# GpSimd's first read terms before the last step of the rotation, and other work in other places, in a macaron layer

**Profiler page.** The page is one execution under the profiler, slowest core; times in us unless marked ns, Lnnn a source line. Parts: engine busy times, 40 slices in busy tenths (PEclk is TensorE's granted clock), DMA queues, the critical chain, the costliest instruction groups (busy, mean ns, idle before and its releaser), DMA issues.

```text
span 1104.5 us, 19431 instructions
## 1 busy us (share of the span) xinstructions
PE 834.5 (76%) x5216; PEld 685.5 (62%) x5217; DVE 808.9 (73%) x1944; ACT 479.9 (43%) x868; POOL 682.1 (62%) x789
## 2 busy tenths in 40 slices
PE   6169999999696976389846986550262689999993
PEld 6168999999543534244444445350242689999993
DVE  4675555556758999899898989898965755665565
ACT  2564444444357426524473546420115644444441
POOL 0307777766108985498959996798710067777752
PEclk9998999999896985659766986655555789999997
DMA  9201111112300000000000000000007011111135
GB/s 374 83 3 49 46 48 48 48 43 81 129 0 39 19 1 1 1 19 1 1 1 1 1 0 1 0 1 0 1 0 305 1 49 48 45 47 48 48 77 207
DMA packets 16216, 52.82 MB, mean 48 GB/s; under 512 B 5464, under 2 KB 5856, under 8 KB 15392
## 3 DMA queue, kind: packets, MB, share of 16 engines
q1 hardware_dynamic: 7072, 33.57, 8.0%
q0 software_dynamic: 9088, 18.63, 6.0%
HBM read 35.53 MB, written 16.65 MB: 47 GB/s over the span
## 4 chain that ended last, share of the span: by engine, by line
PE 46%; DVE 20%; POOL 20%; ACT 8%; issue 4%; DMA 0%; DVEq 0%; POOLq 0%; SPq 0%; ACTq 0%; PEldq 0%
PE gate_up_ps L569 23%; PE xt_eo_ps L579 12%; POOL arena L1825 4%; DVE arena L1582 3%; PE turn L630 3%; DVE gate_up_ps L1627 2%; ACT arena L808 2%; DVE arena L1621 2%; PE turn L527 2%; POOL arena L1875 2%; DVE arena L1608 2%; PE turn L508 2%; DVE xt_eo_ps L1618 2%; PE xt_eo_ps L556 1%; POOL arena L1828 1%
## 5 line engine op out<-in xcount | busy, mean ns | idle before, releaser
L569 PE MATMUL gate_up_ps<-arena 128*128 128x128 f32 x2272 | 280.0, 277 | 0.0
L569 PEld LDWEIGHTS gate_up_ps<-arena 128*128 128x128 f32 x2272 | 268.1, 194 | 0.0
L1764 POOL DMA_INDIRECT arena<-xn_dram,token_of x142 | 140.0, 986 | 147.8 <-DVE token_of L1341 103.5
L1780 POOL DMA_INDIRECT y_dram<-arena,dest_of x142 | 145.2, 1023 | 92.2 <-issue 51.5
L851 ACT ACTIVATE arena<-gate_up_ps 128x512 f32<-128x512 f32 x142 | 84.9, 598 | 167.7 <-PE gate_up_ps L569 167.7
L579 PE MATMUL xt_eo_ps<-arena 128*128 x1136 | 150.2, 275 | 1.3 <-DVE arena L1378 1.3
L579 PEld LDWEIGHTS xt_eo_ps<-arena 128*128 128x128 f32 x1136 | 138.2, 192 | 1.7 <-issue 1.7
L1369 DVE TENSOR_TENSOR arena<-arena,gate_up_ps 128x512 f32<-128x512 f32 x142 | 97.5, 687 | 53.2 <-ACT arena L851 32.4
L1385 DVE COPY arena<-arena 128x512 f32 x142 | 61.4, 432 | 78.2 <-issue 77.3
L857 ACT ACTIVATE arena<-arena 128x512 f32 x142 | 89.6, 631 | 58.0 <-PE gate_up_ps L569 56.6
L1912 POOL TENSOR_TENSOR arena<-states,arena 128x512 f32<-128x512 f32 x64 | 81.6, 1274 | 45.2 <-ACT arena L1119 34.9
(11 more groups left out here) (269 smaller groups left out, 1526.0 us busy)
## 6 DMA issues: line engine op xcount, KB each, us to landing
arena<-y_dram SPq DMA_DIRECT2D x16, 512.0 KB, 4.2
xn_dram<-arena SPq DMA_DIRECT2D x10, 512.0 KB, 3.2
arena<-gate_wt SPq DMA_DIRECT2D x2, 2048.0 KB, 10.4
arena<-up_wt SPq DMA_DIRECT2D x2, 2048.0 KB, 15.0
arena<-down_wt SPq DMA_DIRECT2D x2, 2048.0 KB, 20.1
arena<-xn_dram,token_of POOLq DMA_INDIRECT x142, 2.6
y_dram<-arena,dest_of POOLq DMA_INDIRECT x142, 2.3
X<-hidden SPq DMA_DIRECT2D x4, 512.0 KB, 6.2
```

Of the source, the lines that this page charges most:

```text
L569: last = pe.matmul(ps[:, k % 2, c * P:(c + 1) * P], weights[:, k % 2, c * P:(c + 1) * P], xsT[:, k % 2, :], start=True, stop=True)
L1764: pool.indirect_dma_start(out=rows[:, k, :], out_offset=None, in_=xn_dram, in_offset=bass.IndirectOffsetOnAxis(ap=token_of[:, j:j + 1], ax ...
L1780: pool.indirect_dma_start(out=y_dram, out_offset=bass.IndirectOffsetOnAxis(ap=dest_of[:, j:j + 1], axis=0), in_=eo[:, j % STORES, :], in_o ...
```

**Timings so far.**

| | before |
|---|---|
| median of 3 runs | 1107.68 us (1106.27 to 1108.98) |
| the profiled execution | 1106.35 us |
| span of its profile | 1104.5 us |
| PE busy | 834.5 us (76%) |
| DVE busy | 808.9 us (73%) |
| POOL busy | 682.1 us (62%) |
| ACT busy | 479.9 us (43%) |
| one attention block, GpSimd's rotation of block 2 to that of block 3 | 580.02 to 695.92 us |

**Computes.**

```python
x = x + 0.5 * ffn(layernorm(x), router_w, gate_w, up_w, down_w)
x = x + attn(layernorm(x), ...)
x = x + 0.5 * ffn(layernorm(x), router_w, gate_w, up_w, down_w)

def ffn(xf):                       # 8 experts of width 512, the two best of each token
    probs = softmax(xf @ router_w.T); topk_p, topk_i = top_k(probs, 2); topk_p /= topk_p.sum(-1)
    for e in range(8):
        out += mask_e * (silu(xf @ gate_w[e].T) * (xf @ up_w[e].T)) @ down_w[e].T * mean_w_e

def step(carry, x):                # over 512 steps, for 8 sequences
    vec, St = carry
    vp = einsum('bpi,pij->bpj', vec.reshape(b, D // 2, 2), W_block)
    rot = stack([x1 * ca - x2 * sa, x1 * sa + x2 * ca])     # x1, x2 = vp[..., 0], vp[..., 1]
    vec_new = u * rot + r * c
    delta = vt - einsum('bhij,bhi->bhj', St, kt)            # 16 heads of 8 x 8
    S_new = at * St + bt * (kt[..., :, None] * delta[..., None, :])
    read = einsum('bhij,bhi->bhj', S_new, qt)
out = (concatenate([rmsnorm(reads), rmsnorm(vec_states)]) @ W_out + b_out) * sigmoid(og_in)
```

**Patch.** GpSimd makes the first 4 of a block's 16 read products ahead of the last step of its rotation, not behind all of it. On ScalarE the sines of the next block go ahead of the norms of the keys, and the inputs of the next rotation ahead of the outputs of this one. On VectorE the elementwise products of the queries go ahead of the wait for the norms of the reads. In the last block, the output's part without memory is computed early, in two banks of `gate_up_ps`; the squares of the reads are taken in two pieces; the block is added to `X` and its moments taken by halves, with the moments of block 2 behind them. In the router, a table of exponentials is asked for early, and ScalarE's 32 normalised tiles are split at other places around the exponentials and the counts (`TILES_BY`). GpSimd's scaling of the weights no longer waits for the normalised rows.

```diff
 LAST_ORDER = (("T", 3), ("L", 3))
+TILES_BY = ((6, 8, 18), (16, 20, 28))
 TURN_USES = 3
...
-                        if phase:
+                        if phase == 0:
+                            pe.wait_ge(x_in[n], 16)
+                        elif n + 1 < NB:
                             pe.wait_ge(att_free, n + 2)
-                        else:
-                            pe.wait_ge(x_in[n], 16)
                         for half in range(2):
+                            if phase and n + 1 == NB:
+                                pe.wait_ge(last_rows, half + 1)
                             pe.wait_ge(turn_free, u + 1)
...
+            def y_without_memory(n, half, to):
+
+                pe.wait_ge(yv_ready, 2 * n + half + 1)
+                pe.matmul(to, ident, yv[:, 4 * half:4 * half + 4, :].rearrange("p b d -> p (b d)"),
+                          start=True, stop=False)
+                pe.matmul(to, ones[0:1, :], over(lc[0:1, L_BOUT:L_BOUT + D], 1, 4), start=False, stop=False)
...
                 u = 0
@@ -701,10 +712,17 @@
...
-                pe.wait_ge(reads_squared, n + 1)
+                y_banks = [bank(U + 9 + half) for half in range(2)]
+                if n + 1 == NB:
+                    y_banks = [gate_up_ps[:, 2 + half, :] for half in range(2)]
+                    pe.wait_ge(states_kept, (len(PARTS) - 1) * (n + 1) + KEPT_CREDIT)
+                    for half in range(2):
+                        y_without_memory(n, half, y_banks[half])
+
                 pe.wait_ge(q_ss_ready, n + 1)
                 pe.wait_ge(turn_free, U + u + 1)
                 pe.matmul(bank(U + u)[:, 0:P], ident, q_ss[:, n % 2, :], start=True, stop=False)
+                pe.wait_ge(reads_squared, n + 1)
                 for j in range(HD):
                     last = pe.matmul(bank(U + u)[:, 0:P], reads_sq[:, j, :], ident, start=False, stop=(j == HD - 1))
...
-                pe.wait_ge(mem_ready, 2 * (n + 1))
                 for half in range(2):
+                    pe.wait_ge(mem_ready, 2 * n + half + 1)
...
                 for half in range(2):
-                    pe.wait_ge(yv_ready, 2 * n + half + 1)
                     pe.wait_ge(turn_free, U + u + 1)
-                    pe.matmul(bank(U + u), ident, yv[:, 4 * half:4 * half + 4, :].rearrange("p b d -> p (b d)"),
-                              start=True, stop=False)
-                    pe.matmul(bank(U + u), ones[0:1, :], over(lc[0:1, L_BOUT:L_BOUT + D], 1, 4), start=False, stop=False)
+                    if n + 1 < NB:
+                        y_without_memory(n, half, y_banks[half])
                     pe.wait_ge(memT_ready, 2 * n + half + 1)
                     for k in range(4):
-                        last = pe.matmul(bank(U + u)[:, k * D:(k + 1) * D], memT[:, 4 * half + k, :],
+                        last = pe.matmul(y_banks[half][:, k * D:(k + 1) * D], memT[:, 4 * half + k, :],
                                          mem_w[:, :], start=False, stop=(k == 3))
                     last.then_inc(turned, 1)
...
             def router(u, phase):
-                normalised_rows(phase, 0, 2)
+                done, by_exps, by_counts = TILES_BY[phase]
+
+                act.activation(router_tmp[:, 0, phase, 0:1], eps_ln, ACT.Exp)
+                normalised_tiles(phase, done, by_exps)
                 act.wait_ge(shifted, 2 * (phase + 1))
                 act.activation(router_tmp[:, 2], router_tmp[:, 1], ACT.Exp).then_inc(exps_ready, 1)
-                normalised_rows(phase, 2, NB)
...
                 act.wait_ge(turned, u + 1)
                 counts = turn[:, u % 2, :].rearrange("p (k m e) -> p k m e", k=2, e=E)
                 by_expert = router_tmp[:, 9].rearrange("p m e -> p (m e)").rearrange("p (e m) -> p e m", e=E)
                 act.activation(by_expert, counts[:, 1].rearrange("p m e -> p e m"), ACT.Copy)
                 act.activation(router_tmp[:, 8], counts[:, 0], ACT.Copy).then_inc(turn_free, 1)
+                normalised_tiles(phase, by_counts, TILES)
...
             def memory_out(n, U, more):
                 u = 4
 
+                t0 = 0
+                if not more:
+                    t0 = PARTS[3] * CK
+                    act.wait_ge(terms_used, READS * n + 3 * CK + 4)
+                    act.activation(reads_sq[:, :, 0:t0], reads[:, 0:t0].rearrange("p t j -> p j t"), ACT.Square)
                 act.wait_ge(reads_ready, n + 1)
-                act.activation(reads_sq, reads.rearrange("p t j -> p j t"), ACT.Square).then_inc(reads_squared, 1)
+                act.activation(reads_sq[:, :, t0:], reads[:, t0:].rearrange("p t j -> p j t"),
+                               ACT.Square).then_inc(reads_squared, 1)
...
+                if not more:
+                    normalised_tiles(1, 0, TILES_BY[1][0])
...
                         query_squares()
                         fold(n + 1)
                         rotation_squares(n)
+                        sin_cos(n + 1)
                         lane_norms(n + 1, ring_of_stage(n + 1))
...
                     rotation_roots(n, ring_of_project(n))
                     keep_states(n, 3)
-                    rotation_out(n, ring_of_project(n))
                     if more:
-                        sin_cos(n + 1)
                         spread(n + 1, 0)
                         spread(n + 1, 1)
+                    rotation_out(n, ring_of_project(n))
                     memory_out(n, ring_of_project(n), more)
...
             scores_of(RING_ROUTER1, 0, FIRST_ORDER[:5])
             root(0, 0)
-            scores_of(RING_ROUTER1 + TURN_USES * 2 + 2, 0, FIRST_ORDER[5:])
+            scores_of(RING_ROUTER1 + TURN_USES * 2 + 2, 0, FIRST_ORDER[5:6])
+            normalised_tiles(0, 0, TILES_BY[0][0])
+            scores_of(RING_ROUTER1 + TURN_USES * 3 + 1, 0, FIRST_ORDER[6:])
             root(1, 0)
             router(RING_PICKS[0], 0)
...
                 else:
-                    rows_moments(3, 1)
                     rows_spreads(1, 1)
...
                     dve.wait_ge(states_kept, kept(n - 1, 4))
                 raw = [by_step(kk_raw[:, d, :]) for d in range(3)]
-                dots(k_t, raw, 1)
+                dot_sums(dot_terms(k_t, raw, 1))
...
-            def query_products(n):
+            def query_raw():
+                return [qk[:, :, 0::CK + 1]] + [by_step(qk_raw[:, d, :]) for d in range(3)]
+
+            def query_terms(n):
 
                 dve.wait_ge(qk_squared, n + 1)
+                return dot_terms(q_t, query_raw(), 0)
+
+            def query_products(n, made):
+
                 at_distance = [qk[:, :, CK * d::CK + 1] for d in range(CK)]
-                raw = [at_distance[0]] + [by_step(qk_raw[:, d, :]) for d in range(3)]
-                dots(q_t, raw, 0)
+                raw = query_raw()
+                dot_sums(made)
...
                 if more:
                     key_products(n + 1)
+                    query_dots = query_terms(n + 1)
...
                     rows_moments(0, 1)
...
                 if more:
-                    query_products(n + 1)
+                    query_products(n + 1, query_dots)
                     solve(n + 1)
                 else:
-                    rows_moments(2, 1)
                     rows_spreads(0, 1)
                     dve.wait_ge(turn_free, HALF_DONE[1] + RING_CREDIT)
                     picks(0, 1)
 
...
                     u = U + 9 + half
                     dve.wait_ge(turned, u + 1)
                     bs = slice(4 * half, 4 * half + 4)
-                    dve.tensor_tensor(ym[:, bs], turn[:, u % 2, :].rearrange("p (b d) -> p b d", d=D),
+                    y_bank = turn[:, u % 2, :] if more else gate_up_ps[:, 2 + half, :]
+                    dve.tensor_tensor(ym[:, bs], y_bank.rearrange("p (b d) -> p b d", d=D),
                                       gates[:, n % 2, bs], ALU.mult).then_inc(y_taken, 1)
+                    if not more:
+                        dve.wait_ge(y_taken, 2 * n + half + 1)
+                        dve.tensor_tensor(xb[:, bs], xb[:, bs], ym[:, bs], ALU.add).then_inc(last_rows, 1)
+                        dve.wait_ge(last_rows, half + 1)
+                        link(block_moments(n, 4 * half, 4 * half + 4))
+                if not more:
+                    dve.sem_inc(att_free, 1)
+                    rows_moments(2, 1)
+                    dve.sem_inc(r_var, 1)
+                    return
                 dve.wait_ge(y_taken, 2 * (n + 1))
-                xb = X[:, n * B:(n + 1) * B, :]
                 link(dve.tensor_tensor(xb, xb, ym, ALU.add))
                 dve.sem_inc(att_free, 1)
...
                 link(pool.tensor_tensor(halves_of[0], halves_of[0], halves_of[1], ALU.add))
                 link(pool.tensor_tensor(vec_c[:, 1], halves_of[0], first_map[:, :, 2], ALU.add))
 
+                read_terms(n, 0, CK)
+
                 halves = [vprod[:, k * 2 * n_t:(k + 1) * 2 * n_t] for k in range(2)]
                 for c in range(2):
```

(31 more changed lines are left out.)

**After the run.** New time over old: 0.9711, so faster.

The changed kernel takes 1076.53 us (median of 4 runs, 1072.94 to 1077.99) against 1108.33 us before (the three runs of the table above and a fourth of 1110.41 us). The ratio is 0.9711, with a 95% interval of 0.9688 to 0.9733: 31.8 us less, faster. The profiled execution took 1077.99 us, with a span of 1076.2 us. That is 28.3 us under the span before. It was the slowest of the four executions, so the two traces show somewhat less than the medians.

The account below looks back on a forecast made before the run. Attention was bound by a chain of waits through VectorE, ScalarE and GpSimd, 115.9 us a block; experts by TensorE. Gains of 15.5 + 10 + 13 + 3, about 41 us, were cut to 38: 1070 us, range 1060 to 1085.

Parts of the forecast that it names:

- The routers: Both routers: VectorE's 5.4 us waits for counts give about 6.5 us each; the first router's scan, with its neighbours, 3 us.
- The attention blocks: Attention part: 4.7 us for blocks 1 and 2, 3 us for block 0, 3.2 us in the last: about 15.5 us.
- the first products, made before the rotation's last step, come early enough: Attention blocks: early read products on GpSimd remove VectorE's 3.2 us idling for the first read product.
- 3.2 us give about 2.2: Attention blocks: roots of the keys, ready about 1 us before use, become the limit, so 3.2 us give about 2.2.
- The end of the last block: Last block's end: bias and rotation products leave the chain; halves, shorter squares and later moments join: about 10 us.
- The other side: Attention: rotation sets block length; four 1.8 us products lengthen three blocks 7 us each beyond routers' return, about 1112 us; slower 0.01.
- the next wait: Whole kernel: some of the about 41 us gain will be caught by another wait, so 38 us less was forecast.

**Why the prediction was right on the whole, and 6 us too high in its gain.**

The forecast was 1070 us, from 1060 to 1085 us, made of a sum of 41 us less 3 us for waits that would come up next. Measured were 1076.5 us, 31.8 us less than before. The main cause of the gain is the work around the two routers: with that part alone undone the kernel took 1092.5 us, so it carries 16.0 of the 31.8 us. The traces divide their 28.3 us like this: 9.8 us up to the first recurrence (the first router), 3.6 us over blocks 0 to 2, 16.7 us from the last recurrence to the second router's scan, and 1.7 us given back behind it. The 16.7 us are 3.6 us for the read products, 6.6 us at the end of the block and 6.5 us in the second router.

**The routers, forecast 16 us: the size right.** The steps were that VectorE waited 5.4 us for counts that TensorE had ready, while ScalarE was at 16 tiles and a table load, and that the first scan ran slowly beside GpSimd's scaling of the weights. The two waits for the counts fell to 1.7 us, the scan from 3.73 to 0.69 us, and undoing this part cost 16.0 us. But the wait that was named gives only 3.7 us a router. The other 2.9 us of the 6.5 us forecast for each are a second wait behind the same 16 tiles, VectorE's for the exponentials, which was 2.90 us in both routers before and is gone.

**The attention blocks, forecast 15.5 us: the direction right, the size half.** The traces show 3.6 us over blocks 0 to 2 and, in the last block, a wait of 3.6 us for the first read product gone. Two steps missed, and the sum holds only for the parts together.

- The step "the first products, made before the rotation's last step, come early enough" named the wrong part. With all products behind the rotation again, but ScalarE's new order kept, the kernel took 1071.9 us (against 1076.5 us with the change, the intervals overlap), and VectorE did not wait for GpSimd in blocks 1 and 2. The rotation's earlier start is enough. In block 0 the early products cost: GpSimd stood 11.3 us before kept states that ScalarE copies only at 396 us, the rest of the rotation waited behind it, and VectorE waited 4.5 us where it had waited 0.7 us. The forecast counted 3 us gained in block 0; it was 116.0 us after 115.9 us, and 112.3 us without the early products.
- The step "3.2 us give about 2.2" in each block was right about the roots of the keys, which VectorE now waits for (1.1 and 0.6 us). Its reading was not: before the change they were ready 2.2 us ahead of their use (565.12 and 567.37 us), not about 1 us; about 1 us is what a VectorE that is 3.2 us earlier waits for them. And the step left out what else a rotation that starts earlier runs into. It lay beside VectorE's copy of the halo (0.17 to 1.79 us), and the addition to `X` came to lie beside other products of GpSimd (1.22 to 1.82 us): 2.2 us in block 1 and 1.8 us in block 2. With ScalarE's old order, which starts the rotation later, the kernel took 1076.3 us and the copy 0.17 us again in every block; the addition was 1.22 us in block 1 and 2.05 us in block 2. In block 2 of the changed kernel TensorE's output, at a granted clock of 0.50, then became the end (1.5 us). These terms are about what blocks 1 and 2 lack: 4.7 us each were forecast, 2.2 and 1.5 us came. The Trainium skill, on the page GPSIMD Engine Reference, section "1. Specifications", says that GpSimd shares its SBUF interfaces with VectorE and that VectorE's instructions in a two-port mode or with two SBUF inputs contend with it. The trace agrees for two inputs: the addition of two SBUF tensors slowed, while the products with a PSUM input beside GpSimd's kept their 0.69 us. The copy has one input; that it ran in a two-port mode is not shown here.
- The gains were added up, 2.5 us for the norms of the reads and 2.2 us for GpSimd, as if they were independent. For both together that holds, but for the terms above; for either alone it does not. With both of GpSimd's parts undone, and the queries' products kept, the kernel took 1087.3 us and blocks 0 to 2 took 347.1 us against 347.6 us before: a round from GpSimd's rotation through VectorE's steps and ScalarE's spreads to the next rotation, of 116.7 and 116.8 us, set the length, and VectorE's wait for GpSimd grew from 3.2 to 6.1 and 4.9 us. The wait for the norms lies outside this round, so filling it alone gains nothing. With only the queries' products undone, the kernel took 1083.8 us and blocks 1 and 2 took 115.7 and 115.8 us, as before the change, for another reason: the wait for GpSimd was gone, but waits for the roots of the keys (1.3 and 2.1 us) and copies and additions that were slower beside GpSimd (2.2 and 1.9 us) took its place.

**The end of the last block, forecast 10 us: mis-sized, 6.6 us in the trace.** The path from the reads' squares to the last scores fell from 30.7 to 24.1 us. The part of the output without memory left the end of the chain, as forecast, but in its new place TensorE was still at it, 8.1 us of products at a granted clock of 0.50, when the squares were there: the norm's root came 6.87 us after the squares' start, although these were 1.4 us shorter, against 6.35 us before. And when TensorE's output was complete, at 801.7 us, VectorE was at the router's picks and took it 1.8 us later. With this part alone undone the kernel took 1080.0 us, 3.5 us more, with overlapping intervals. Its last stretch was 4.2 us longer in the trace, and it had 2.3 us from TensorE's clock that the kernel before did not have, since its last output products (from 807.3 us on) ran at 1.00 and not at 0.50, and those ahead of them in part above 0.50. What decides that clock stays open, and so does how much of the 6.6 us belongs to the code and how much to the clock: the changed kernel, too, ran its last 16 products at 1.00.

**The other side, 1112 us** by a rotation that is 7 us longer a block, did not come about: blocks 1 to 3 were not longer than before. In the changed kernel the rotation also started earlier and fewer products followed it; with ScalarE's old order, where it did not start earlier, VectorE waited 1.9 us at most for GpSimd in block 1 and not at all in block 2. In block 0 VectorE's wait grew by 3.8 us, but there GpSimd had also stood 11.3 us for the kept states.

Against the forecast, the blocks and the read product of the last one fell short by 8.3 us (7.2 of 15.5 us) and the end of the last block by 3.4 us, while 3 us had been held back for "the next wait". What came behind the second scan took 1.7 us more than before, but that stretch took from 249.7 to 255.4 us in the changed kernel and the six made from it, so the 1.7 us say nothing. The medians are 31.8 us apart where the two spans are 28.3 us apart, which leaves 6 us between the forecast and the measured time.

**What to carry to other kernels.**

Two waits of one engine in one loop need not be two gains. Follow the round that sets the loop's length from engine to engine: a wait that lies outside it is slack, and filling it only lengthens the wait inside. Ask what the length would be with each wait taken out alone, and which wait or slower instruction comes next. Work put ahead of a step inherits the waits of its own inputs, so look at when they are ready in the first round as well as in the steady ones. And an engine that is started earlier runs beside other instructions: look at what lies in the window that it moves into.

**What the runs showed of the hardware.**

VectorE's copy of 128x24 elements took 0.17 us alone and 1.76 to 1.79 us beside GpSimd's product of 128x1024, over ten times as long; the scan of 128x256 went from 0.69 to 3.73 us beside a product of 128x1664 (3.7 us). The traces show that the short instruction stands until the GpSimd instruction beside it is done, rather than running at part speed, since its length follows from how much of the other was left. In the changed kernel the copy began 0.6 us after the product and took 1.79 us in block 1, and began 0.4 us before the end of a product and took 0.47 us in block 0; in both cases it ended within 0.1 us of the product's end (567.81 and 567.77 us; 456.48 and 456.43 us). It goes the other way too: beside VectorE's addition to `X` (1.22 us) a GpSimd product of 128x128 took 1.47 us and not 0.46 us in the kernel before.

TensorE's granted clock goes between two levels, 0.5 and 1.0 (1.2 and 2.4 GHz), inside this stretch, and kernels with the same products in the same order do not have it at the same places. In the kernel before, TensorE had no product from 787 to 800 us; the clock was 0.50 there and up to 812 us, 1.00 from 812.8 to 816 us, and 0.50 over the output products from 816.5 us on. In the kernel with the end of the last block as before it was 0.97 from 797 to 800.6 us, 0.50 from 800.8 to 807 us, and 1.00 from 807.3 us on, so the second pair of 512 columns took 1.12 us there and not 2.07 us. The changed kernel had 0.50 over 12.5 us in which TensorE was busy nearly throughout (783.7 to 796.2 us), and 0.99 from 796.4 to 806.8 us, with its last 16 products. What the clock gives or takes here, 2.3 us, is as much as the smaller edits, so a change of a few us at such a place is not to be read from one trace.
